# The order of GpSimd's gathers and scatter-adds in a mixture of experts: three gathers behind each of nine add groups, fifteen ahead of the first

## The chip, the cores and the metric

The kernel runs on one core of a Trainium2 chip. The metric is the device time of one execution in microseconds. A core has five engines, each with a program of its own: TensorE (PE, matrix multiplication; PEld is its weight load), VectorE (DVE), ScalarE (ACT), GpSimd (POOL) and SyncE (SP), which here only issues transfers. They wait for each other through semaphores. Transfers run on 16 DMA engines.

## The reference

One layer: a state-space mixer, then a mixture of experts, each behind a layer norm and with a residual. 4096 tokens of 512 numbers. The change lies in the experts:

```
x = L0_attn_u
x = x + mixer(layernorm(x))          # projection, convolution, chunked scan, gate, projection
x = x + experts(layernorm(x))

logits = x @ gate_w.T                # 12 experts, each token goes to the best 2
rw, sel = top_k(softmax(logits), 2); rw = rw / rw.sum(-1)
for each expert e:                   # at most cap = 427 tokens
    tok, slot = the first cap tokens (in order) that chose e
    xs = x[tok]
    h  = silu((xs @ w1.T) * (xs @ w3.T)) @ w2.T
    out[tok] += h * rw[tok, slot]
```

## The kernel before

The first five sixths of the program are the mixer: 16 blocks of 256 tokens, whose normed rows (512 numbers and 4 of routing) are written to a buffer in HBM, `normed`, and whose sum with the residual goes to `out`. None of that is touched.

Then come the experts, 12 in turn, each with up to 432 token rows (`ROWS`), in four pieces (`CT = 4`): three of 128 rows and one of 48.

- GpSimd **gathers** the rows of an expert from `normed` by indirect DMA: three gathers of 128 rows into `XS[r]` (line 1455), and for even experts a fourth one into `XL` (line 1460), which brings the last 48 rows of this expert and of the next. So an even expert has 4 gathers and an odd one 3: 42 in all. There are four sets of buffers (`HELD = 4`), `r = e % 4`.
- TensorE transposes an expert's rows when all its gathers have landed (`turn`, line 1528), multiplies by the first layers (`up`, line 1540) and by the second one (`down`, lines 1560 and 1561). Its order is written out by hand: `turn(e)`, the first quarter of `up(e)`, `down(e - 1)`, the rest of `up(e)`. So the second layer of an expert stands behind the transposes of the next.
- ScalarE and VectorE scale the four pieces of `down` with the routing weights into `YS[r]` (lines 1624 and 1765). VectorE also writes the list of target rows (`TO`, line 1737, semaphore `v_to`) and splits the weights of the next expert (line 1741).
- GpSimd **adds** the scaled rows to `out` by four indirect DMAs that accumulate (`add`, line 1468). Two experts may add to the same row, so GpSimd waits until the four have landed (`added`) before it issues the next expert's adds.
- SyncE loads each expert's weights (lines 1421 and 1424) as soon as VectorE has split those of two experts before.

GpSimd's program sets the order of gathers and adds. Before, gathers go by whole experts: those of experts 0 to 4 (18) ahead of the first add, then in a loop over experts `add(e - 4)`, all gathers of expert `e + 1`, `added(e - 4)`, until the gathers have run out; the last five add groups stand alone. A gather waits for the index list (`v_ix`) and, since its buffer is used again, for the expert that had it: for TensorE's transposes (`p_turn`) and VectorE's reading of the routing columns (`v_to`). The gather into `XL` waits for the same of one expert later. All waits of a transfer stand ahead of it in GpSimd's program, and hold up everything behind it.

Of the kernel before, what the change touches and what calls it, by code (L numbers as in the profile page):

```python
# [28 lines left out]
DC = DM // P  # L29
# [7 lines left out]
EXPERTS, FF, TOPK = 12, 64, 2  # L37
CAP = -(-TOK * 5 // (EXPERTS * 4))
CAPP = 512
CT = CAPP // P  # L40
# [1278 lines left out]
def experts(nc, tab, w13, w2, xn_d, out_d, SH, TOP, REV):  # L1319
# [10 lines left out]
    HELD = 4  # L1330
# [4 lines left out]
    with ctx:  # L1335
# [3 lines left out]
        def sem(name):  # L1339
            return ctx.enter_context(nc.semaphore(name))  # L1340
# [46 lines left out]
        v_ix, v_to, p_turn, a_xt, v_xt, p_h, a_h3, v_hp, a_ht, a_hs, v_hs, a_w2, v_w2, a_w13, v_w13, p_down, a_down, v_down = (  # L1387
            sem(x) for x in "v_ix v_to p_turn a_xt v_xt p_h a_h3 v_hp a_ht a_hs v_hs a_w2 v_w2 a_w13 v_w13 p_down a_down v_down".split())
        g_carried = sem("g_carried")
# [3 lines left out]
        def at(eng, s, value):  # L1393

            if not (isinstance(value, int) and value <= 0):
                eng.wait_ge(s, value)

        def known(n):
            return isinstance(n, int)
# [16 lines left out]
        @block.sync  # L1416
        def _(sp):
            def weights(e, r, m):
                b = r % 2
                at(sp, v_w13, e - 1)  # L1420
                sp.dma_start(W13[b][:, :, :], w13[bass.ds(e, 1), :, :].rearrange("o (c p) f -> p (o c) f", p=P)).then_inc(d_wt[r], 16)
                at(sp, v_w2, e - 1)
                for k in range(2):
                    sp.dma_start(W2[b][k * FF:(k + 1) * FF, :], w2[bass.ds(e, 1), :, :].rearrange("o f d -> (o f) d")).then_inc(d_wt[r], 16)

            weights(0, 0, 0)
            weights(1, 1, 0)
            sp.wait_ge(v_side, 1)
            for s in range(BATCH):
                t = slice((s + 1) * (NT // BATCH) - Q, (s + 1) * (NT // BATCH))  # L1430
                sp.dma_start(side_of(xn_d, t), SH[:, t, :]).then_inc(d_side, 16)
            for e in range(2, HELD):
                weights(e, e, 0)
            with sp.Fori(1, EXPERTS // HELD) as i:
                for r in range(HELD):
                    weights(i * HELD + r, r, i)

        @block.gpsimd
        def _(pool):

            pool.wait_ge(v_piece, 1)
            for k in range(0, N2, 2 * PART):
                t = slice(k, k + 2 * PART)
                pool.tensor_tensor(VALS[:, t, :].rearrange("p t (q e) -> p t q e", q=CT),  # L1444
                                   PIECE[:, t, :].rearrange("p t (q o) -> p t q o", o=1).to_broadcast([P, 2 * PART, CT, EXPERTS]),
                                   NUMBERS[:, t, :].rearrange("p t (o e) -> p t o e", o=1).to_broadcast([P, 2 * PART, CT, EXPERTS]),
                                   ALU.mult).then_inc(g_vals, 1)

            def gather(e, r):
                pool.wait_ge(v_ix, e + 1)  # L1450
                at(pool, p_turn, (e - HELD + 1) * DC)
                at(pool, v_to, e - HELD + 1)
                pool.sem_inc(g_carried, 1)
                for q in range(CT - 1):
                    pool.indirect_dma_start(XS[r][:, q, :], None, xn_d, bass.IndirectOffsetOnAxis(ap=IX[r][:, q:q + 1], axis=0)).then_inc(d_xs[r], 16)  # L1455
                if r % 2 == 0:
                    at(pool, p_turn, (e - HELD + 2) * DC)
                    at(pool, v_to, e - HELD + 2)
                    pool.sem_inc(g_carried, 1)
                    pool.indirect_dma_start(XL[r // 2][:, :], None, xn_d, bass.IndirectOffsetOnAxis(ap=IXL[r // 2][:, 0:1], axis=0)).then_inc(d_xs[r], 16)  # L1460

            def add(e, r):

                pool.wait_ge(a_down, (e + 1) * 2)
                pool.wait_ge(v_down, (e + 1) * 2)
                pool.sem_inc(g_carried, 1)  # L1466
                for q in range(CT):
                    pool.indirect_dma_start(out_d, bass.IndirectOffsetOnAxis(ap=TO[r][0:WIDTH[q], q:q + 1], axis=0), YS[r][0:WIDTH[q], q, :], None,  # L1468
                                            compute_op=ALU.add).then_inc(d_ys[r], 16)

            def added(r, m):

                pool.wait_ge(d_ys[r], (m + 1) * (16 * CT))

            def expert(e, r, m):

                if not (known(e) and e < HELD):
                    add(e - HELD, r)
                if not (known(e) and e == EXPERTS - 1):
                    gather(e + 1, (r + 1) % HELD)  # L1480
                if not (known(e) and e < HELD):
                    added(r, m - 1)

            pool.wait_ge(d_side, BATCH * 16)
            gather(0, 0)
            for e in range(HELD):
                expert(e, e, 0)
            with pool.Fori(1, EXPERTS // HELD - 1) as i:
                for r in range(HELD):
                    expert(i * HELD + r, r, i)  # L1490
            for e in range(EXPERTS - HELD, EXPERTS):
                expert(e, e % HELD, e // HELD)
            for e in range(EXPERTS - HELD, EXPERTS):
                add(e, e % HELD)
                added(e % HELD, e // HELD)

        @block.tensor
# [339 lines left out]
```

## Time and profile before

| | |
|---|---|
| median of 3 runs | 1143.94 us (1143.16 to 1144.69) |
| the profiled execution | 1144.8 us, span 1143.0 us |
| busy: PE / PEld / DVE / ACT / POOL | 1004.7 / 904.2 / 864.2 / 651.4 / 363.5 us |
| DMA | 71.29 MB, mean 62 GB/s |
| first gather, first add, last add (POOL timeline) | 969.12, 997.70, 1132.49 us |
| 48 adds, line 1468 | 73.7 us, 1536 ns each |
| 36 gathers, line 1455; 6 gathers, line 1460 | 36.6 us, 1016 ns each; 5.8 us, 969 ns each |

All times count from the start of the span. The busy shares of the whole span tell of the mixer; the experts begin at about 950. A gather or add counts as busy on POOL only while GpSimd writes its descriptors; the transfer itself lands later and is seen in the landing times and in the DMA share.

### The profile page before, as it was taken

How to read it: one execution, taken by the hardware profiler on the slowest of the kernel's cores; microseconds unless marked ns; L12 is line 12 of the kernel's file. 1: busy time of each engine (PE TensorE's matmuls, PEld its weight loads, DVE VectorE, ACT ScalarE, POOL GpSimd, SP SyncE). 2: the span in 40 equal slices, each digit the busy share in tenths (PEclk: the TensorE clock that was granted, in tenths of full speed). 3: DMA queues.
4: the chain of work that ended last, by engine and by line, in shares of the span. 5: the costliest groups of instructions: out<-in, count | busy, mean ns of one | idle time of the engine just before them, and what ended most of it. 6: DMA issues, size and time to landing. Idle time of an engine off the chain costs nothing. (4 is left out here: it accounts for less than half of the span.)

```text
span 1143.0 us, 20831 instructions
## 1 busy us (share of the span) xinstructions
PE 1004.7 (88%) x7477; PEld 904.2 (79%) x7477; DVE 864.2 (76%) x2207; ACT 651.4 (57%) x1568; POOL 363.5 (32%) x278
## 2 busy tenths in 40 slices
PE   5689999999999999999999999999999763787730
PEld 5679999999989899999999989999999553565520
DVE  6878878787979797979797979797877657585620
ACT  5746575756666666566666566665756323564520
POOL 1121413131313131313132232313131412678854
PEclk9889999999999999999999999999999875797865
DMA  8010201010101011111111110102010141799864
GB/s 265 22 37 2 74 19 57 20 57 19 57 19 57 35 42 38 39 38 38 38 39 42 34 56 20 63 12 75 1 57 1 39 107 47 210 212 185 170 91 62
DMA packets 47269, 71.29 MB, mean 62 GB/s; under 512 B 12144, under 2 KB 19056, under 8 KB 47152
## 3 DMA queue, kind: packets, MB, share of 16 engines
q1 hardware_dynamic: 37856, 48.46, 13.1%
q0 software_dynamic: 9312, 21.52, 10.3%
q8 instruction: 59, 0.97, 0.3%
q14 instruction: 42, 0.34, 0.1%
HBM read 42.51 MB, written 28.51 MB: 62 GB/s over the span
## 5 line engine op out<-in xcount | busy, mean ns | idle before, releaser
L401 PE MATMUL bank<-uL,WH 128*128 128x256 f32 x1088 | 319.3, 293 | 10.3 <-ACT XC L726 9.5
L401 PE MATMUL bank<-uH,WL 128*128 128x256 f32 x1088 | 308.2, 283 | 0.0
L401 PE MATMUL bank<-uH,WH 128*128 128x256 f32 x1088 | 307.5, 283 | 0.0
L401 PEld LDWEIGHTS bank<-uL,WH 128*128 128x128 f32 x1088 | 207.1, 190 | 20.3 <-issue 7.8
L1050 DVE SCALAR_TENSOR_TENSOR XC<-RAW,CW,XC 128x256 f32<-128x256 f32 x384 | 217.4, 631 | 0.0
L401 PEld LDWEIGHTS bank<-uH,WL 128*128 128x128 f32 x1088 | 207.2, 190 | 2.0
L401 PEld LDWEIGHTS bank<-uH,WH 128*128 128x128 f32 x1088 | 206.8, 190 | 0.0
L718 ACT COPY RAW<-bank 128x256 f32<-128x256 f32 x144 | 54.3, 377 | 146.2 <-DVE XC L1050 94.5
L373 POOL TENSOR_TENSOR XC<-XC 128x512 f32<-128x512 f32 x48 | 62.0, 1293 | 216.7 <-ACT XC L780 214.4
L593 PE MATMUL bank<-OL,GH 128*128 128x512 f32 x256 | 104.2, 407 | 0.0
L593 PE MATMUL bank<-OH,GH 128*128 128x512 f32 x256 | 101.3, 396 | 0.0
L593 PE MATMUL bank<-OH,GL 128*128 128x512 f32 x256 | 101.2, 395 | 0.0
L357 POOL TENSOR_TENSOR M<-M,CBM 128x512 f32<-128x512 f32 x64 | 83.8, 1329 | 52.3 <-ACT M L752 52.3
L347 POOL TENSOR_TENSOR AH<-A1H,TAB 128x1024 fp32r<-128x1024 f32 x15 | 29.2, 1949 | 207.4 <-PE bank L521 207.4
L744 ACT ACTIVATE SZ<-bank 128x256 f32<-128x256 f32 x128 | 48.1, 376 | 73.6 <-PE bank L401 72.7
L1171 DVE TENSOR_TENSOR GL<-XC,GH 128x512 fp32r<-128x512 f32 x64 | 44.1, 688 | 53.5 <-ACT GH L776 53.5
L1468 POOL DMA_INDIRECT out<-YS,TO x48 | 73.7, 1536 | 31.0 <-issue 16.7
L726 ACT ACTIVATE XC<-bank,CB_,CW 128x256 f32<-128x256 f32 x128 | 74.2, 580 | 0.0
L364 POOL COPY S<-SN 128x512 f32<-128x512 f32 x16 | 13.3, 832 | 184.0 <-PE bank L568 184.0
L1161 DVE SCALAR_TENSOR_TENSOR XC<-XC,DSK,bank 128x256 f32<-128x256 f32 x128 | 55.3, 473 | 16.3 <-PE bank L568 16.3
L559 PE MATMUL bank<-M,XD 128*128 128x128 f32 x512 | 62.5, 275 | 3.1 <-POOL M L357 2.0
L559 PEld LDWEIGHTS bank<-M,XD 128*128 128x128 f32 x512 | 59.8, 192 | 3.5 <-POOL M L357 2.3
(236 smaller groups left out, 2209.0 us busy)
## 6 DMA issues: line engine op xcount, KB each, us to landing
U<-u SPq DMA_DIRECT2D x16, 512.0 KB, 3.7
X<-u SPq DMA_DIRECT2D x16, 512.0 KB, 3.7
out<-X SPq DMA_DIRECT2D x16, 512.0 KB, 2.8
normed<-XN SPq DMA_DIRECT2D x16, 512.0 KB, 2.8
W<-w SPq DMA_DIRECT2D x12, 256.0 KB, 3.9
W<-w SPq DMA_DIRECT2D x24, 128.0 KB, 4.8
XC<-w_in SPq DMA_DIRECT2D x2, 512.0 KB, 6.1
XD<-w_in SPq DMA_DIRECT2D x2, 512.0 KB, 7.8
```

What stands on the lines that cost most here:

```text
L357: pool.tensor_tensor(part, part, CBM[:, s // 2, :].rearrange("p (o l) -> p o l", o=1).to_broadcast([P, 4, P]), ALU.mult).then_inc(g_m, 1)
L373: pool.tensor_tensor(XC[b][:, two(0), :], XC[b][:, two(0), :], XC[b][:, two(g), :], ALU.add).then_inc(g_part, 1)
L401: mm = nc.tensor.matmul(out, w[:, c, wcols], x[:, c, ucols], start=k == 0, stop=k == 3 * DC - 1)
L559: nc.tensor.matmul(HB[s][:, k * BT + q * P:k * BT + (q + 1) * P], XD[:, q, h * P:(h + 1) * P], M[:, q, h, :], start=k == 0 and q == 0, sto ...
L593: mm = nc.tensor.matmul(LB[q][:, :], x[g % 2][:, k, t], w[:, h, :], start=g == 0 and k == 0 and i == 0, stop=g == 3 and k == 1 and i == 2)
L718: nc.scalar.copy(RAW[:, ring(c), 3:3 + BT], src).then_inc(a_raw, 1)
L726: nc.scalar.activation(dst, src, ACT.Identity, bias=CB_[:, c:c + 1], scale=CW[:, c, 3:4]).then_inc(a_piece, 1)
L744: nc.scalar.activation(SZ[:, GATE[k], :], IP[(NX + k + 1) % 2][:, 0:BT], ACT.Silu).then_inc(a_piece, 1)
L1050: op = nc.vector.scalar_tensor_tensor(dst, RAW[:, ring(c), k:k + BT], CW[:, c, k:k + 1], dst, ALU.mult, ALU.add)
L1161: op = nc.vector.scalar_tensor_tensor(XC[b][:, h, :], XC[b][:, h, :], DSK[:, h:h + 1], HB[g][:, k * BT:(k + 1) * BT], ALU.mult, ALU.add)
L1171: nc.vector.tensor_tensor(GL[g % 2][:, :, :], XC[b][:, two(g), :], GH[g % 2][:, :, :].bitcast(F32), ALU.subtract).then_inc(v_gl, 1)
L1468: pool.indirect_dma_start(out_d, bass.IndirectOffsetOnAxis(ap=TO[r][0:WIDTH[q], q:q + 1], axis=0), YS[r][0:WIDTH[q], q, :], None, compute_ ...
```

## The change

`gather(e, r)`, which issued all gathers of an expert, becomes `gather(e, q)`, which issues one of them. The waits for the expert's index list and buffer stand ahead of its first, those for `XL` ahead of its fourth. All 42 are put in a list; the first 15 are issued ahead of all adds, and then three behind each of the first nine add groups, ahead of the wait for its landing. The loops are written out.

```diff
-            def gather(e, r):
-                pool.wait_ge(v_ix, e + 1)
-                at(pool, p_turn, (e - HELD + 1) * DC)
-                at(pool, v_to, e - HELD + 1)
-                pool.sem_inc(g_carried, 1)
-                for q in range(CT - 1):
+            def gather(e, q):
+
+                r = e % HELD
+                if q == 0:
+                    pool.wait_ge(v_ix, e + 1)
+                    at(pool, p_turn, (e - HELD + 1) * DC)
+                    at(pool, v_to, e - HELD + 1)
+                    pool.sem_inc(g_carried, 1)
+                if q < CT - 1:
                     pool.indirect_dma_start(XS[r][:, q, :], None, xn_d, bass.IndirectOffsetOnAxis(ap=IX[r][:, q:q + 1], axis=0)).then_inc(d_xs[r], 16)
-                if r % 2 == 0:
+                else:
                     at(pool, p_turn, (e - HELD + 2) * DC)
                     at(pool, v_to, e - HELD + 2)
                     pool.sem_inc(g_carried, 1)
...
-            def expert(e, r, m):
-
-                if not (known(e) and e < HELD):
-                    add(e - HELD, r)
-                if not (known(e) and e == EXPERTS - 1):
-                    gather(e + 1, (r + 1) % HELD)
-                if not (known(e) and e < HELD):
-                    added(r, m - 1)
+            BETWEEN = 3
+            gathers = [(e, q) for e in range(EXPERTS) for q in range(CT - e % 2)]
+            first = len(gathers) - BETWEEN * (EXPERTS - 3)

             pool.wait_ge(d_side, BATCH * 16)
-            gather(0, 0)
-            for e in range(HELD):
-                expert(e, e, 0)
-            with pool.Fori(1, EXPERTS // HELD - 1) as i:
-                for r in range(HELD):
-                    expert(i * HELD + r, r, i)
-            for e in range(EXPERTS - HELD, EXPERTS):
-                expert(e, e % HELD, e // HELD)
-            for e in range(EXPERTS - HELD, EXPERTS):
+            for e, q in gathers[:first]:
+                gather(e, q)
+            for e in range(EXPERTS):
                 add(e, e % HELD)
+                for o, q in gathers[first + e * BETWEEN:first + (e + 1) * BETWEEN]:
+                    gather(o, q)
                 added(e % HELD, e // HELD)
```

GpSimd ahead of the first adds, before, with the waits in brackets; `XS0` and `XL0` here hold expert 4, `YS0` expert 0:

```order
L1455 DMA XS3<-normed,IX3 128x516 [waits v_ix]
L1455 DMA XS3<-normed,IX3 128x516 x2
L1455 DMA XS0<-normed,IX0 128x516 [waits v_to,v_ix,p_turn]
L1455 DMA XS0<-normed,IX0 128x516 x2
L1460 DMA XL0<-normed,IXL0 112x516 [waits p_turn,v_to]
L1488 UNCONDITIONAL_BRANCH
L1468 DMA out<-YS0,TO0 4608x512 [waits a_down,v_down]
L1468 DMA out<-YS0,TO0 4608x512 x3
```

The same place in the changed kernel:

```order
L1458 DMA XS3<-normed,IX3 128x516 [waits v_ix]
L1458 DMA XS3<-normed,IX3 128x516 x2
L1458 DMA XS0<-normed,IX0 128x516 [waits v_to,v_ix,p_turn]
L1471 DMA out<-YS0,TO0 4608x512 [waits a_down,v_down]
L1471 DMA out<-YS0,TO0 4608x512 x3
L1458 DMA XS0<-normed,IX0 128x516 x2
L1463 DMA XL0<-normed,IXL0 112x516 [waits p_turn,v_to]
L1471 DMA out<-YS1,TO1 4608x512 [waits v_down,d_ys0,a_down]
```

Of expert 4's gathers one stays ahead of the first adds, and three now stand behind them.

GpSimd at the end, before; the adds are those of experts 5 (`YS1`) to 11:

```order
L1455 DMA XS1<-normed,IX1 128x516 x3
L1468 DMA out<-YS1,TO1 4608x512 x4
L1455 DMA XS2<-normed,IX2 128x516 x3
L1460 DMA XL1<-normed,IXL1 112x516
L1468 DMA out<-YS2,TO2 4608x512 x4
L1455 DMA XS3<-normed,IX3 128x516 x3
L1468 DMA out<-YS3,TO3 4608x512 x4
L1468 DMA out<-YS0,TO0 4608x512 x4
L1468 DMA out<-YS1,TO1 4608x512 x4
L1468 DMA out<-YS2,TO2 4608x512 x4
L1468 DMA out<-YS3,TO3 4608x512 x4
```

And in the changed kernel, from the adds of expert 7 (`YS3`) on:

```order
L1471 DMA out<-YS3,TO3 4608x512 x4
L1458 DMA XS2<-normed,IX2 128x516 x2
L1463 DMA XL1<-normed,IXL1 112x516
L1471 DMA out<-YS0,TO0 4608x512 x4
L1458 DMA XS3<-normed,IX3 128x516 x3
L1471 DMA out<-YS1,TO1 4608x512 x4
L1471 DMA out<-YS2,TO2 4608x512 x4
L1471 DMA out<-YS3,TO3 4608x512 x4
```

The last gathers of expert 11 (`XS3`) moved from behind the adds of expert 6 to behind those of expert 8, and those that complete expert 10 from behind the adds of expert 5 to behind those of expert 7. In between, the places of the last gather of experts 5 to 9 are: behind adds 1 (third of three), 3 (first), 4 (first), 5 (second) and 6 (second).

## Rows read from the trace of the kernel before

**Rows 1.** The page, chain that ended last: share of the span by line.

```profile
POOL out L1468 4%; DMA out<-YS,TO 3%; POOL XS L1455 1%; PE ebank L1528 1%; PE ebank L1540 1%; POOL VALS L1444 0%; DMA XL<-normed,IXL 0%; DMA XS<-normed,IX 0%; PE ebank L1560 0%; POOL XL L1460 0%; PE ebank L1561 0%; DVE HP L1755 0%; ACT H L1609 0%; DVE TO L1737 0%; POOLq L1466 0%
```

**Rows 2.** Timeline, POOL: start, length in us, instruction, idle before and its releaser.

```profile
989.06 1.08 POOL L1455 DMA_INDIRECT XS<-normed,IX  x1 [2.10 <-PE ebank L1528]
...
996.25 1.14 POOL L1460 DMA_INDIRECT XL<-normed,IXL  x1 [3.60 <-issue]
997.70 1.62 POOL L1468 DMA_INDIRECT out<-YS,TO  x1 [0.31 <-issue]
...
1009.76 1.62 POOL L1468 DMA_INDIRECT out<-YS,TO  x1 [0.90 <-DMA out<-YS,TO]
...
1023.21 1.63 POOL L1468 DMA_INDIRECT out<-YS,TO  x1 [1.29 <-DMA out<-YS,TO]
...
1034.56 1.62 POOL L1468 DMA_INDIRECT out<-YS,TO  x1 [0.30 <-issue]
...
1047.09 1.62 POOL L1468 DMA_INDIRECT out<-YS,TO  x1 [0.30 <-DVE TO L1737]
...
1058.66 1.62 POOL L1468 DMA_INDIRECT out<-YS,TO  x1 [0.30 <-issue]
...
1071.74 1.63 POOL L1468 DMA_INDIRECT out<-YS,TO  x1 [0.30 <-issue]
...
1082.98 1.62 POOL L1468 DMA_INDIRECT out<-YS,TO  x1 [0.30 <-issue]
...
1093.88 1.55 POOL L1468 DMA_INDIRECT out<-YS,TO  x1 [3.84 <-DMA out<-YS,TO]
...
1126.89 1.57 POOL L1468 DMA_INDIRECT out<-YS,TO  x1 [4.50 <-issue]
```

**Rows 3.** Timeline, DVE: expert 0's scaled rows, expert 1's list of target rows.

```profile
990.98 1.44 DVE L1765 TENSOR_SCALAR YS<-ebank,WT 128x512 f32<-128x512 f32 x2
...
995.28 0.16 DVE L1737 COPY TO<-add_to 128x4 uint32<-128x4 uint32 x1
```

**Rows 4.** Timeline, POOL: first and third gather behind the adds at 1071.74.

```profile
1079.10 1.04 POOL L1455 DMA_INDIRECT XS<-normed,IX  x1 [0.30 <-issue]
...
1081.73 0.95 POOL L1455 DMA_INDIRECT XS<-normed,IX  x1 [0.30 <-issue]
```

**Rows 5.** Timelines, PE and DVE: transposes of experts 10, 11; scaled rows of 9, 10.

```profile
1074.01 0.60 PE L1528 MATMUL ebank<-U,XS 128*128 128x128 f32 x3 [4.26 <-DMA XL<-normed,IXL]
...
1085.55 0.54 PE L1528 MATMUL ebank<-U,XS 128*128 128x128 f32 x3 [1.59 <-DMA XS<-normed,IX]
...
1081.38 1.61 DVE L1765 TENSOR_SCALAR YS<-ebank,WT 128x512 f32<-128x512 f32 x2 [2.00 <-PE ebank L1561]
...
1091.07 0.74 DVE L1765 TENSOR_SCALAR YS<-ebank,WT 48x512 f32<-48x512 f32 x1 [0.21 <-PE ebank L1561]
```

**Rows 6.** Landings: gathers 1079:1082, 1041.95:1045; adds 1009.8:1016; weight loads, two and all from 997.7.

```profile
DMA to landing us min/median/max: 3.7/3.7/3.8
...
DMA to landing us min/median/max: 4.4/4.5/6.0
...
DMA to landing us min/median/max: 5.5/6.0/6.9
...
1015.11 0.38 SPq L1421 DMA_DIRECT2D W<-w  x1
...
1044.31 0.38 SPq L1421 DMA_DIRECT2D W<-w  x1
...
L1421 SPq DMA_DIRECT2D W<-w x7: 381/381/392, 1000.7 to 1062.3; - x7
```

**Rows 7.** Stretches: us, busy by engine, granted clock, DMA share, GB/s.

```profile
998.00:1035.00 37.00, 33.08 (x153) 24.21 (x152) 29.47 (x74) 24.57 (x48) 28.71 (x23) 0.91 0.97 199
...
1074.00:1081.00 7.00, 6.99 (x23) 5.00 (x24) 2.95 (x5) 3.47 (x7) 5.78 (x5) 0.53 0.98 126
1085.50:1092.00 6.50, 6.45 (x33) 4.83 (x34) 4.70 (x10) 4.15 (x8) 3.93 (x3) 1.00 0.96 127
```

## The prediction

> **What bounds the kernel now.** I read the chain that ended last first [rows 1]. It is spread over the whole program, but its largest single items are GpSimd's accumulating scatters (line 1468, "adds" below) and their landings, and they all lie in the last sixth of the span. So the second view is GpSimd's timeline from the first gather of expert 4 to the end [rows 2]: an add group (four scatters) starts at 997.70, and the next eleven follow without a free stretch until 1126.89. From there to the end of the span (1143.0) is 16.1 us: four scatters, their landing and the end of the program. I write A0 to A11 for the starts of the twelve groups. The time of this stage is A0, plus eleven periods, plus 16.1 us.
>
> The periods come in three kinds. With three gathers behind the adds they are A0-A1, A2-A3, A4-A5 and A6-A7: 12.06, 11.35, 11.57 and 11.24 us, mean 11.555. With four gathers they are A1-A2, A3-A4, A5-A6: 13.45, 12.53 and 13.08 us, mean 13.02. With none, A7 to A11 is 43.91 us, 10.98 each, and there GpSimd sits idle 3.84 us in front of an add group until the one before has landed [rows 2]. That is the point to see: a period with no gathers is hardly shorter than one with three, since the gathers stand in the time in which GpSimd would wait for the landing anyway. The fourth one no longer fits: it costs 13.02 - 11.555 = 1.47 us.
>
> TensorE is not the bound here: the program waits on it only through data. VectorE had scaled expert 9's last rows by 1082.99 [rows 5], when even expert 8's adds began only at 1093.88 [rows 2] and expert 9's a period later: over 20 us of slack.
>
> **The change, part by part.**
>
> 1. The first add group goes ahead of three gathers. Before it, GpSimd now issues 15 gathers, not 18. The fifteenth (expert 4's first) starts at 989.06, held by TensorE's transposes of expert 0 [rows 2]; all before it is as it was. Next stood two more gathers and one at 996.25, idle 3.60 us ahead of it. The view calls that "issue", but the code says what it waits for: v_to of expert 1, which VectorE wrote at 995.28 + 0.16 = 995.44 [rows 3]. Now the add comes next, and it waits for expert 0's scaled rows: VectorE ends them at 990.98 + 1.44 = 992.42 [rows 3]. From VectorE's end to GpSimd's start took 996.25 - 995.44 = 0.81 us there, and I take as much here. A0 becomes 993.23, which is **4.5 us earlier**. The gathers behind it then find their waits long fulfilled, so nothing of the 3.60 us comes back.
>
> 2. The periods. Now nine of them carry three gathers and two carry none: 9 x 11.555 + 2 x 10.98 = 104.0 + 22.0 = 126.0 us. Before, A0 to A11 took 129.2. That is **3.2 us less**: three periods lose a fourth gather, two empty ones take three gathers for 0.6 us each. The cover for these gathers is the landing of the adds; if it were gone, three issues would cost the distance from 1079.10 to 1082.98, 3.9 us a period [rows 2, 4].
>
> 3. What the moved gathers put at risk. TensorE runs expert e's second layer only after the transposes of expert e+1, so the adds of e wait for the gathers of e+1. Before, these came some four periods ahead; from expert 6 on they now come two ahead. Behind A6 the first gather starts 7.36 and the third 9.99 us after the adds; TensorE started on the data at 1085.55, 3.82 after the third's issue [rows 2, 4, 5]. From the start of the transposes to VectorE's last scaled row I read 1082.99 - 1074.01 = 8.98 us when the granted clock was 0.53 of full speed (mostly the 1.2 GHz level, after 4.26 us of idle) and 1091.81 - 1085.55 = 6.26 when it was 1.00 (2.4 GHz, after 1.59 us of idle) [rows 5, 7]. With 0.81 for the signal, a last gather in third place needs 9.99 + 3.82 + 8.98 + 0.81 = 23.6 us, in first place 21.0, in second 22.3. Two periods give 23.1. Adds 5 and 6 (first place) and 7 and 8 (second) are in time with quiet DMA engines; 9 and 10 (third) are 0.5 and, since an empty period follows, 1.1 us late at the slow clock and 2 us early at the fast one. The two clocks should alternate here, as they did before: a slow expert leaves TensorE little idle before the next. Of three gathers around the weight load at 1044.31 one landed in 6.0 us, where 3.7 is the quiet value [rows 6]; where that meets add 7 or 8, it is up to 1.5 us late. All fast gives 0, all slow with weight loads about 5. I take **2.0 us**, one late group of about 1 us at the end and one in the middle, by the quiet landing rows, as no weight load is left that late.
>
> Here a rule of the Trainium skill speaks against the change. The skill's page "DMA: Bandwidth & Descriptors", section "Rules for kernel authors", says to issue a transfer early, compute, and wait late; this change issues the later gathers two periods ahead in place of four. The trace agrees with the rule only where the wait ends last, and before it did not. The same page ("Anatomy of one DMA — SWDGE (gpsimd) path") fits a transfer as 2.0 us plus bytes over 436 GB/s, which for 128 x 516 x 4 bytes would be 2.6 us; by that estimate no group would be late and the sum 2 us lower. The rows show 3.7 us for it, and they decide.
>
> 4. The loops on GpSimd are written out: two register and branch instructions go, at nothing in either direction against 0.3 us gaps. SyncE's, TensorE's, ScalarE's and VectorE's programs are the same; SyncE's weight loads wait for VectorE and shift with the experts.
>
> Sum: -4.5 - 3.2 + 2.0 = **-5.7 us**. The profiled execution took 1144.8 (span 1143.0) and would take 1139.1; the median of the runs before is 1143.94, so I forecast **1138.2 us**.
>
> **The rivals.**
>
> *The adds' landing sets the period (DMA bound).* The DMA engines were 0.97 busy from 998 to 1035 [rows 7], and of the adds beside the weight load at 1015.11 one took 6.9 us to land [rows 6]. For it: the first period, with three gathers, was 12.06 and ended on an add's landing. Against: the other three ended on GpSimd's issue. Were all nine 12.06 and 1 us lost to late gathers: 993.23 + 108.5 + 1 + 22.0 + 16.1 = 1140.9 against 1143.0, that is 1141.8: within 0.2%. (I count 0.2%, 2.3 us, as what a measurement can tell from no change.) The skill's same page ("Issuing engines are not separate DMA queues") holds that transfers of all issuers share the 16 engines and interleave; the weight rows agree.
>
> *Slower: the weight loads meet the adds.* Before, seven loads fell in eleven periods and one of them, 5.35 us behind the adds' start, made its period 13.45 [rows 2, 6]. The loads follow VectorE, and VectorE now follows the gathers, so their place in the period is set by the same rhythm and could repeat. Seven periods of 13.45 and two of 11.24: 116.6 + 22.0 from 993.23, plus 16.1, is 1148.0 against 1143.0, that is **1149**. It decides from a mean period of 12.4 us. Against: six of the seven loads did not do that, and the last experts leave no loads.
>
> *Late gathers throughout.* This is the rule above as a mechanism here: slow clock and 6.0 us landings from A4 on make pairs of periods 23.2 (A4 to A6), 24.5 (to A8) and 25.8 us (to A10) long, 73.4 from A4 at 1039.5; A11 then is 1123.9, the gain 3.0, the time 1140.9. Against: the clock was full in every second case and weight loads end before expert 9.
>
> *The change doesn't bring A0 forward.* If the first add waited for something else until 997.70, 4.5 us go: 1142.7. Rows 3 speak against it.
>
> *Better.* Nine periods of 11.24, two of 10.90, none late: 993.23 + 101.2 + 21.8 + 16.1 = 1132.3 against 1143.0, that is 1133.2.
>
> **How the numbers follow.** My forecast (1134 to 1141) gets 0.65, better 0.08, DMA bound 0.09, late gathers 0.09, A0 unmoved 0.03, slower 0.06. Faster takes the first two, two thirds of late gathers and a little of DMA bound: 0.80. Same is the rest of those and A0 unmoved: 0.14. Slower: 0.06. The range leaves out the slower case and the lower half of better: 1133.5 to 1142.5.
>
> **What would show it.** In the changed profile: the first add near 993.3, in front of expert 4's second gather; nine spacings of 11.2 to 12.1 us, none near 13; the two last ones near 11; GpSimd idle ahead of adds 7, 9 or 10 on VectorE's or ScalarE's scaled rows, not over 2 us each; from A11 to the end 16.1. I am wrong if the mean of the nine is above 12, if groups wait over 2 us for rows, or if A0 stays.

## The result and the profile after

The changed kernel takes **1141.9 us** in the median, the kernel before 1144.28 us on the same chips: ratio **0.9978** (95% interval 0.9970 to 0.9986). That is 2.4 us faster. The sign is the one forecast, and the time lies inside the wide range (1133.5 to 1142.5). But it lies above the 1134 to 1141 that the forecast called its own, and less than half of the 5.7 us came. The profiled execution took 1142.07 us with a span of 1140.0, against 1144.8 and 1143.0 before.

GpSimd's timeline of the changed kernel answers to [rows 2] (start, length in us, instruction, idle time before it and its releaser; line 1471 are the adds, line 1458 the gathers into `XS`; of each add group the first row stands, and three gathers):

```profile
967.58 1.25 POOL L1458 DMA_INDIRECT XS<-normed,IX  x1 [4.93 <-issue]
...
987.39 1.07 POOL L1458 DMA_INDIRECT XS<-normed,IX  x1 [1.91 <-PE ebank L1524]
991.62 1.83 POOL L1471 DMA_INDIRECT out<-YS,TO  x1 [3.15 <-DVE YS L1761]
...
1004.46 1.62 POOL L1471 DMA_INDIRECT out<-YS,TO  x1 [1.57 <-ACT YS L1620]
...
1014.39 1.75 POOL L1458 DMA_INDIRECT XS<-normed,IX  x1 [0.30 <-issue]
1016.44 1.62 POOL L1471 DMA_INDIRECT out<-YS,TO  x1 [0.30 <-issue]
...
1027.68 1.62 POOL L1471 DMA_INDIRECT out<-YS,TO  x1 [0.30 <-issue]
...
1039.76 1.62 POOL L1471 DMA_INDIRECT out<-YS,TO  x1 [1.19 <-DMA out<-YS,TO]
...
1049.68 1.94 POOL L1458 DMA_INDIRECT XS<-normed,IX  x1 [0.30 <-DVE YS L1761]
1051.93 1.62 POOL L1471 DMA_INDIRECT out<-YS,TO  x1 [0.30 <-issue]
...
1063.95 1.62 POOL L1471 DMA_INDIRECT out<-YS,TO  x1 [0.94 <-DMA out<-YS,TO]
...
1077.04 1.77 POOL L1471 DMA_INDIRECT out<-YS,TO  x1 [2.17 <-DVE YS L1761]
...
1088.52 1.62 POOL L1471 DMA_INDIRECT out<-YS,TO  x1 [0.30 <-issue]
...
1101.81 1.77 POOL L1471 DMA_INDIRECT out<-YS,TO  x1 [2.32 <-DVE YS L1761]
...
1112.93 1.56 POOL L1471 DMA_INDIRECT out<-YS,TO  x1 [3.91 <-DMA out<-YS,TO]
...
1124.44 1.57 POOL L1471 DMA_INDIRECT out<-YS,TO  x1 [4.55 <-issue]
```

The differences of these starts are the periods A0-A1 to A10-A11. The last column says what stood in front of the group that ends the period; the load column says when behind the group's start a weight load began (line 1421).

| period | before: gathers, us | after: gathers, us | load after | after ended by |
|---|---|---|---|---|
| A0 | 3, 12.06 | 3, 12.84 | +7.4 | the last add's landing |
| A1 | 4, 13.45 | 3, 11.98 | +1.5, +10.4 | a gather of 1.75 us |
| A2 | 3, 11.35 | 3, 11.24 | none | issue |
| A3 | 4, 12.53 | 3, 12.08 | +3.1 | landing |
| A4 | 3, 11.57 | 3, 12.17 | +10.6 | a gather of 1.94 us |
| A5 | 4, 13.08 | 3, 12.02 | +6.2 | landing |
| A6 | 3, 11.24 | 3, 13.09 | +12.9 | expert 7's scaled rows |
| A7 | 0, 10.90 | 3, 11.48 | none | issue |
| A8 | 0, 10.87 | 3, 13.29 | none | expert 9's scaled rows |
| A9, A10 | 0, 22.14 | 0, 22.63 | none | idle time, as before |

(The 1.57 us ahead of 1004.46 is put down to ScalarE's rows, but the group started 0.86 us after the last add of the group before had landed, as it did behind the other landings.)

So the stage reads, with the forecast beside it: the first gather 1.5 us earlier (forecast 0; the code ahead of it is untouched, and its start lay between 966.7 and 969.1 in the profiles of all runs, the kernel before having the latest, so I count these 1.5 us as chance and not as an effect of the change); from there to A0 24.04 us in place of 28.58, **-4.5** (forecast -4.5); A0 to A11 132.8 in place of 129.2, **+3.6** (forecast -3.2 + 2.0 = -1.2); A11 to the end 15.6 in place of 16.1, -0.5 (forecast 0). The sum, -2.9, is the span's. What is missing against the forecast is 4.8 us between A0 and A11.

The landings of two add groups show what the loads do to them: the group at 991.62, with a load 7.4 us behind its start, and the quiet one at 1016.44 (line 1471, adds of each window):

```profile
L1471 POOL DMA_INDIRECT out<-YS,TO x4: 1379/1575/1827, 991.6 to 997.5; - x4
...
DMA to landing us min/median/max: 5.5/5.8/6.1
...
L1471 POOL DMA_INDIRECT out<-YS,TO x4: 1372/1568/1620, 1016.4 to 1022.1; - x4
...
DMA to landing us min/median/max: 4.7/5.4/5.7
```

The group's end is its last add, the one of 48 rows: it landed 6.1 us after its start in the first and 4.7 in the second.

The late groups show in TensorE's timeline, the answer to [rows 5]: the transposes of experts 8, 10 and 11.

```profile
1066.07 0.90 PE L1524 MATMUL ebank<-U,XS 128*128 128x128 f32 x3 [7.79 <-DMA XL<-normed,IXL]
...
1091.00 0.90 PE L1524 MATMUL ebank<-U,XS 128*128 128x128 f32 x3 [6.43 <-DMA XL<-normed,IXL]
...
1102.50 0.55 PE L1524 MATMUL ebank<-U,XS 128*128 128x128 f32 x3 [0.63 <-DMA XS<-normed,IX]
```

VectorE's last scaled rows behind the first two (48 rows, experts 7 and 9), and its splits of weights at two places:

```profile
1014.04 0.67 DVE L1737 TENSOR_TENSOR W13L<-W,W13H 128x512 fp32r<-128x512 f32 x1
1014.64 0.67 DVE L1741 TENSOR_TENSOR W2L<-W,W2H 128x512 fp32r<-128x512 f32 x1
...
1049.53 0.67 DVE L1737 TENSOR_TENSOR W13L<-W,W13H 128x512 fp32r<-128x512 f32 x1
1050.13 0.68 DVE L1741 TENSOR_TENSOR W2L<-W,W2H 128x512 fp32r<-128x512 f32 x1
...
1075.36 0.74 DVE L1761 TENSOR_SCALAR YS<-ebank,WT 48x512 f32<-48x512 f32 x1 [0.88 <-PE ebank L1557]
...
1100.14 0.74 DVE L1761 TENSOR_SCALAR YS<-ebank,WT 48x512 f32<-48x512 f32 x1 [0.72 <-PE ebank L1557]
```

And the stretches of experts 8 to 11 (columns as in [rows 7]; the eighth is the granted clock):

```profile
1066.00:1076.00 10.00, 9.93 (x30) 7.07 (x31) 4.34 (x7) 5.16 (x10) 7.34 (x6) 0.51 0.94 146
1077.00:1084.00 7.00, 7.00 (x36) 5.08 (x36) 6.13 (x15) 5.79 (x11) 6.05 (x4) 1.00 0.86 153
1091.00:1101.00 10.00, 10.00 (x33) 7.18 (x34) 4.57 (x8) 5.22 (x10) 6.96 (x6) 0.56 0.90 150
1102.50:1109.00 6.50, 6.50 (x33) 4.87 (x34) 5.46 (x13) 4.15 (x8) 5.58 (x4) 1.00 0.80 90
```

Experts 8 and 10, whose last gather stands in second and third place two periods ahead, find TensorE idle for 7.79 and 6.43 us; after that the clock is granted at 0.51 and 0.56, mostly the 1.2 GHz level. From the transposes to VectorE's last row it takes 1076.10 - 1066.07 = 10.03 us and 1100.88 - 1091.00 = 9.88 us. Experts 9 and 11 follow at once and run at 1.00, the 2.4 GHz level.

The landing of the gather into `XL` that completes each of the two differs (line 1463, issued at 1060.78 for expert 8 and at 1087.28 for expert 10):

```profile
DMA to landing us min/median/max: 5.2/5.2/5.2
...
DMA to landing us min/median/max: 3.6/3.6/3.6
```

The first was issued 2.7 us behind a weight load (1058.10), the second with none near.

### The profile page after: what moved, and what is told of

The parts are those of the page before. It is cut to its first block and busy times, and to the rows that moved or that the text cites. A ratio compares the mean times of both kernels' runs of the same rounds, so it can differ in the third digit from the quotient of the medians.

```text
span 1140.0 us, 20829 instructions
## 1 busy us (share of the span) xinstructions
PE 1007.6 (88%) x7477; PEld 905.5 (79%) x7477; DVE 863.9 (76%) x2207; ACT 651.4 (57%) x1568; POOL 365.1 (32%) x278
## 3 DMA queue, kind: packets, MB, share of 16 engines
q0 software_dynamic: 9312, 21.52, 10.4%
## 5 line engine op out<-in xcount | busy, mean ns | idle before, releaser
L401 PE MATMUL bank<-uL,WH 128*128 128x256 f32 x1088 | 318.7, 293 | 10.3 <-ACT XC L726 9.5
L1471 POOL DMA_INDIRECT out<-YS,TO x48 | 74.2, 1545 | 32.0 <-issue 16.1
L1524 PE MATMUL ebank<-U,XS 128*128 128x128 f32 x144 | 33.1, 351 | 42.1 <-DMA XL<-normed,IXL 35.5
```

The source lines that it names most:

```text
L401: mm = nc.tensor.matmul(out, w[:, c, wcols], x[:, c, ucols], start=k == 0, stop=k == 3 * DC - 1)
L1524: mm = nc.tensor.transpose(bank[c][:, q * P:q * P + WIDTH[q]], x, tab[part_of, L_ID + first:L_ID + first + WIDTH[q]])
```

## Experiments

The question is where the 4.8 us between A0 and A11 went. My first theory: 3.9 us of GpSimd's idle time is spent waiting for scaled rows at adds 7 and 9 (2.17 and 2.32 less the usual 0.30), where I had forecast 2.0; the rest goes to weight loads, which now all fall into three-gather periods. The rival for the second part: three gathers on GpSimd simply take longer than 11.555 us wherever they stand. All ratios are to the kernel before, in runs on the same chips (medians 1144.15 to 1144.48).

**Weight loads cut to 16 columns.** SyncE's loop of experts 4 to 11 in the changed kernel:

```diff
-                    weights(i * HELD + r, r, i)
+                    little(i * HELD + r, r)
```

where `little` loads columns 0 to 15 of `W13[b][:, 0, :]` and of `W2[b]`.

> The changed kernel, but the weights of experts 4 to 11 are loaded only in their first 16 columns (a part of the computation is left out; the loads keep their places and waits, and carry 1/8 or less of the bytes). In the changed kernel the nine periods with three gathers took 110.2 us, 11.24 to 13.29 each, of which 3.9 us were waits of adds 7 and 9 for scaled rows. Theory 'weight loads': the rest above 11.3 us a period is adds and gathers that land beside a weight load. Then no period ends on an add's landing any more, the nine take about 9 x 11.3 = 101.7 plus 2 to 3 us of waits for rows (add 7's wait falls from 1.9 to 0.5 us since expert 8's last gather lands in 3.7 us, not 5.2; add 9's stays at 2.0), and the time is some 6 us under the changed kernel's, about 1136. Rival 'DMA engines full': adds and gathers alone fill the engines. Then the periods stay near 11.8 and the time near 1141 to 1142.

Measured: 1136.64 us, ratio 0.9935 (0.9917 to 0.9952), about 5 us below the changed kernel. One period seems still to end on an add's landing (0.74 us of idle time ahead of the group at 1060.00, whose rows had long been scaled), against three after the change. The nine periods sum to 104.8 us (110.2 after), nearly the 9 x 11.555 = 104.0 of step 2. Of the 5.4 us, 2.8 are waits for scaled rows (1.1 are left of 3.9), since the gathers land sooner too, and 2.6 are the periods themselves. The traffic of the loads is what the changed kernel pays for.

The same cut in the kernel before:

> The kernel before, with the weights of experts 4 to 11 loaded only in their first 16 columns (left out as in e1). Theory 'weight loads, wherever they fall': before, five of the seven loads lay in the periods with four gathers, so these, not the three-gather ones, bore their cost. Then here the three-gather periods take about 11.3 us and the four-gather ones what GpSimd's issue takes, 7.36 + 4 x 1.29 = 12.5; eleven periods 4 x 11.3 + 3 x 12.5 + 43.9 = 126.6 against 129.2, and the time is 2.6 us under before, about 1141.6; less than the 5.3 us that e1 gained against the changed kernel, since no add waits for rows here. Rival 'loads cost only where few gathers stand' (the mean of 11.55 was GpSimd's own): no period changes by more than 0.3 us and the time stays near 1144.

Measured: 1143.92 us, ratio 1.0003 (0.9993 to 1.0012): nothing. My number fell, and the rival's time stood, though not its condition: A0 grew by 0.66 us, A6 by 0.40 and A1 by 0.36. The waits for a landing that ended A0 and A1 before are gone, but the four-gather periods stayed at 13.81, 12.71 and 13.21 us, since GpSimd's own descriptor writing grew: its adds and gathers in A1 took 11.37 us against 10.01 in the kernel before. Three adds show it, one in A0 and two in A1, which took 1.55 to 1.62 us at the same places before:

```profile
997.41 2.98 POOL L1476 DMA_INDIRECT out<-YS,TO  x1 [0.30 <-issue]
...
1008.20 2.01 POOL L1476 DMA_INDIRECT out<-YS,TO  x1 [0.30 <-issue]
...
1012.40 2.32 POOL L1476 DMA_INDIRECT out<-YS,TO  x1 [0.30 <-DVE YS L1773]
```

Each ran beside a subtraction on VectorE: the first and third beside the two that split weights (997.67 to 998.94 and 1012.01 to 1013.29), the second beside one of expert work (1008.11 to 1008.71). Why they grew here is open: in the kernel before, the split began at the same distance, 0.26 us, behind the start of the same add of A0, and that add took 1.58 us.

**Loads held back.** The full loads of experts 5 to 11, but each only when the add group of five experts before has landed:

```diff
-            with sp.Fori(1, EXPERTS // HELD) as i:
-                for r in range(HELD):
-                    weights(i * HELD + r, r, i)
+            for e in range(HELD, EXPERTS):
+                if e > HELD:
+                    sp.wait_ge(d_ys[(e - 5) % HELD], ((e - 5) // HELD + 1) * (16 * CT))
+                weights(e, e % HELD, e // HELD)
```

> The changed kernel (15 ahead), with SyncE issuing the weights of expert e (5 to 11) only when the adds of expert e - 5 have landed. With 17 ahead this brought the eight three-gather periods from 11.85 to 11.50 us in the mean. Theory 'a load that meets the last adds of a group lengthens a period': no period here ends on an add's landing; apart from waits for rows the nine take 11.5 each, 2.8 us less than in the changed kernel. The loads now run beside the gathers, so the waits of adds 7 and 9 may stay or grow by 1 to 2 us in all: 1139 to 1141. Rival 'the bytes cost the same wherever they fall': 1141.9.

Measured: 1138.82 us, ratio 0.9958 (0.9939 to 0.9976). The loads now begin behind the last add's landing, at +10 to +13 us of a period, and no period ends on a landing by more than 0.05 us. The nine sum to 107.2; without 2.2 + 1.9 us of waiting for rows, which stay (below, GpSimd's timeline), their mean is 11.47 us. So with the same bytes, which now travel beside the next group's first adds (they land 3.0 to 4.4 us after they begin) and no longer beside a group's last one, a three-gather period is as short as step 2 assumed: the last adds of the nine landed in 4.0 to 5.0 us. That tells the meeting of loads and last adds apart from the rival, by which three gathers would take long anywhere. The splits move with the loads, so this run alone does not part the two; with the next one it does.

```profile
1073.06 1.77 POOL L1472 DMA_INDIRECT out<-YS,TO  x1 [2.46 <-DVE YS L1762]
...
1097.46 1.81 POOL L1472 DMA_INDIRECT out<-YS,TO  x1 [2.17 <-DVE YS L1762]
```

**VectorE's splits cut.** Two periods after the change, A1 and A4, ended on a third gather that took 1.75 and 1.94 us to issue where 0.95 is usual. In both cases VectorE was in the two subtractions that split weights, and the gather ended 0.83 and 0.81 us after the second of them (1015.31 and 1050.81). From expert 2 on (the lines are shortened):

```diff
-    tensor_tensor(W13L[b][:, :, :], W13[b][:, :, :], W13H[b][:, :, :], subtract)
+    tensor_tensor(W13L[b][:, :, 0:16], W13[b][:, :, 0:16], W13H[b][:, :, 0:16], subtract)
-    tensor_tensor(W2L[b][:, :], W2[b][:, :], W2H[b][:, :], subtract)
+    tensor_tensor(W2L[b][:, 0:64], W2[b][:, 0:64], W2H[b][:, 0:64], subtract)
```

> The changed kernel, but VectorE's split of the weights of experts 2 to 11 (lines 1737 and 1741) covers 64 columns of 512 (a part of the computation is left out). In the changed kernel three of GpSimd's issues stood out: the adds at 991.62 (1.83 us, 1.57 is usual) and the gathers at 1014.39 and 1049.68 (1.75 and 1.94, 0.95 is usual), each while VectorE made this split. Theory 'the split holds up GpSimd's descriptor writing': no gather takes over 1.4 us, the periods A1-A2 and A4-A5 fall from 12.0 and 12.2 to 11.3, and the time falls by 1.5 to 2, to about 1140. Rival 'the weight transfer's issue by SyncE holds it up' (it comes in the same microsecond): the long gathers stay, 1141.9.

Measured: 1139.99 us, ratio 0.9967 (0.9958 to 0.9977), 1.9 us below the changed kernel. The gathers among the adds (line 1458, minimum, median and maximum length in ns), in the changed kernel:

```profile
L1458 POOL DMA_INDIRECT XS<-normed,IX x23: 944/977/1942, 999.2 to 1098.5; - x23
```

and with the short subtractions:

```profile
L1458 POOL DMA_INDIRECT XS<-normed,IX x23: 942/974/1032, 998.8 to 1097.0; - x23
```

The long issues are gone, though SyncE still issued a weight load beside the third gathers of A1 and A4 (at +10.5 and +10.3 us), so the rival fell. But the periods hardly gained: A1 and A4 now end on a landing, at 12.12 and 11.62 us, A3 and A5 grew to 12.47 and 12.27, and without the waits for rows the nine have a mean of 11.73 us against 11.81. The time came mostly from the rows: VectorE, with less to do, had them ready sooner, and the idle time ahead of adds 7 and 9 fell to 1.58 and 1.18 us. So the long gathers alone do not make the periods long: with them gone, landings ended six of the nine. The Trainium skill, page "SBUF — State Buffer", section "Who interferes with whom", says that a VectorE instruction with two SBUF inputs contends with a GpSimd instruction that reads SBUF; its section "Summary: rules for kernel authors" adds that the second of the two to issue is blocked until the first finishes. The subtraction has two such inputs and the gather reads its index list there; the rows agree with both. Seven more gathers, of 1.71 to 2.08 us, in the runs with 14, 16, 17 and 18 ahead and with the filler (below) ended 0.82 to 0.84 us behind the second subtraction too. That it is the reading of the index list which is held up is argued and not shown.

**The number of gathers ahead.** If the waits at adds 7 and 9 are the price of the late places, one or two gathers more ahead of the first add move every later one forward by a place, and one fewer moves it back. The only edit is the number. With 18 the first add stays behind expert 4's four gathers as in the kernel before, so that run is also the spreading alone:

```diff
-            first = len(gathers) - BETWEEN * (EXPERTS - 3)
+            first = 17
```

and the same with 18, 16 and 14; the expression removed gives 15.

> The changed kernel with 17 gathers ahead of the first adds, not 15: expert 4's second and third are issued in the time in which GpSimd waits for expert 0's scaled rows (3.15 us idle there), and everything behind the adds moves up by two places. Theory 'late gathers': the adds start as early as in the changed kernel (24.0 us after the first gather), adds 7 and 9 no longer wait for rows, 3.9 us go, and the time is about 1138. Rival 'the two waits only hide a wait for the landing': the periods stay as long because the adds' landing ends them; then at most 1 us goes, about 1141. If the two gathers do not fit into the idle time, the adds start up to 1 us later.

> One part of the change alone: 18 gathers ahead of the first adds as before, and then three behind each of the first eight. The first adds should start 28.6 us after the first gather, as before. By the prediction's step 2 the eleven periods take 8 x 11.555 + 3 x 10.98 = 125.4 us against 129.2, and the time is 3.8 us under that of before, about 1140.5. By theory 'weight loads' (a period of three gathers takes what it took in the changed kernel without the waits for rows, 11.81 us): 8 x 11.81 + 3 x 10.98 = 127.4, 1.8 us under before, about 1142.5. By theory 'late gathers' no add waits for rows here, since every gather stands one period earlier.

> The changed kernel with 16 gathers ahead of the first adds (one more), so each later gather moves up by one place. Theory 'late gathers', by its sum (place of the last gather + 3.7 us to land + 10.0 from the transposes to the scaled rows at the slow clock + 0.9): expert 8's last gather comes first behind add 5 (7.4, ready at 22.0 of two periods of 23.6) and expert 10's second behind add 7 (8.7, ready at 23.3 of 23.1 to 23.6), so add 7 waits for nothing and add 9 for less than 0.7 us; 3 to 3.9 us go and the time is 1138 to 1139, between that with 15 (1141.9) and that with 17 (1136.9). Rival 'the gain with 17 comes from something else than the waits for rows': no step between, 1141 to 1142 or 1137.

> The changed kernel with 14 gathers ahead (one fewer): each later gather one place later; expert 10's last one now comes behind add 8 and expert 11's behind add 9. The adds should start as early as with 15, since GpSimd stood idle there. Theory 'late gathers': add 9 follows add 8 only 7.4 + 3.7 + 9.9 + 0.9 = 21.9 us later (13.3 with 15 ahead), add 10 follows add 9 as late (11.1 with 15), add 7 loses about another 1 us: together 19 to 21 us more, about 1162. Rival 'the transposes of the next expert do not hold the adds' (they wait for their own expert's gathers only): at most 1 to 2 us more, about 1143.

| gathers ahead of the first add | us | ratio (95%) | first gather to A0 | waits for scaled rows |
|---|---|---|---|---|
| 14 | 1161.6 | 1.0154 (1.0131 to 1.0176) | 23.82 | four, 1.14 to 12.80 us |
| 15 (the change) | 1141.9 | 0.9978 (0.9970 to 0.9986) | 24.04 | 2.17 and 2.32 us |
| 16 | 1136.58 | 0.9934 (0.9912 to 0.9957) | 23.47 | none |
| 17 | 1136.85 | 0.9935 (0.9922 to 0.9948) | 23.77 | none |
| 18 | 1142.57 | 0.9983 (0.9972 to 0.9993) | 28.21 | none |

16 and 17 are both about 5 us better than the change; my numbers for 16 (1138 to 1139) and for 17 (1138) were too high by 1 to 2 us. With 14 (1162) and, by theory 'weight loads', with 18 (1142.5) they were met; the 1140.5 that step 2 gave for 18 was not. GpSimd's timeline with 17 ahead shows why the two more cost nothing in front of the first add, and that the groups of experts 7 and 9 no longer wait for rows:

```profile
987.31 1.07 POOL L1458 DMA_INDIRECT XS<-normed,IX  x1 [1.62 <-PE ebank L1524]
988.69 0.95 POOL L1458 DMA_INDIRECT XS<-normed,IX  x1 [0.30 <-issue]
989.94 0.94 POOL L1458 DMA_INDIRECT XS<-normed,IX  x1 [0.30 <-issue]
991.53 1.84 POOL L1471 DMA_INDIRECT out<-YS,TO  x1 [0.64 <-issue]
...
1075.04 1.62 POOL L1471 DMA_INDIRECT out<-YS,TO  x1 [0.34 <-issue]
...
1097.01 1.58 POOL L1471 DMA_INDIRECT out<-YS,TO  x1 [2.36 <-DMA out<-YS,TO]
```

The gathers at 988.69 and 989.94 stand in the 3.15 us in which GpSimd waited for expert 0's rows after the change. With 18, the one that waits for `v_to` of expert 1 is among them, and A0 is back where it was. In the profile with 18, five adds and gathers beside VectorE's subtractions took 1.93 to 2.98 us, together 3.9 us more than usual, while the waits for a landing came to 1.9 us: there GpSimd's own issue lengthens the periods more than the landings do.

With 14, the last gather of expert 10 falls behind add 8, one period ahead of the group that needs it. The groups of experts 7, 9 and 10 wait (that of expert 5 had 1.14 us of idle time):

```profile
1078.19 1.88 POOL L1471 DMA_INDIRECT out<-YS,TO  x1 [3.53 <-DVE YS L1761]
...
1111.70 1.77 POOL L1471 DMA_INDIRECT out<-YS,TO  x1 [11.03 <-DVE YS L1761]
...
1133.02 1.58 POOL L1471 DMA_INDIRECT out<-YS,TO  x1 [12.80 <-DVE YS L1761]
```

The change stands one place ahead of a cliff of 20 us. The Trainium skill, page "DMA: Bandwidth & Descriptors", section "Rules for kernel authors", says to issue a transfer early and to wait for it late. From 14 to 16 ahead the table agrees; 18 ahead, 5.7 us slower than 17, shows the other side, where the gather moved forward brings its own wait (for `v_to`) ahead of the first add.

**The earlier first add alone.** 15 ahead, then the gathers by whole experts as before:

```diff
-                for o, q in gathers[first + e * BETWEEN:first + (e + 1) * BETWEEN]:
-                    gather(o, q)
+                for o, q in gathers[first:]:
+                    if o == e + 5 or (e == 0 and o == 4):
+                        gather(o, q)
```

> The other part alone: the first adds go ahead of expert 4's last three gathers, and behind the adds gathers go by whole experts as before (six behind the first adds: expert 4's three and expert 5's). The first adds should start 24.0 us after the first gather. If the early start were worth its 4.5 us whatever follows, the time is about 1139.8. By the view that the stage is GpSimd's issue and three gathers more in the first period cost 3 x 1.29 us less the idle time there, the first period is 15.2 us in place of 12.06, 3.1 of the 4.5 us are given back, and the time is about 1142.9.

Measured: 1143.48 us, ratio 0.9994 (0.9984 to 1.0004). The first add came 22.81 us after the first gather, and almost nothing of that is left at the end: the first period now carries six gathers and takes 15.82 us in place of 12.06. Against the 1144.21 us of the kernel before on that chip, spreading alone (18 ahead, above) gave 1.6 us and the earlier add alone 0.7, which its interval can't tell from nothing; both together, the change gives 2.4.

**TensorE kept busy.** Filler matmuls, which write a bank that the next work overwrites, behind experts 7 and 9, so that the clock should stay up for experts 8 and 10 (the matmul's access patterns are shortened):

```diff
-            over_experts(pe, expert)
+            FILL = {7: 30, 9: 25}
+            for e in range(EXPERTS):
+                expert(e, e % HELD, e // HELD)
+                for _ in range(FILL.get(e, 0)):
+                    nc.tensor.matmul(bank[0][:, 0:half * EXPERTS], NEGR, HOT[:, 0:half, :], start=True, stop=True)
```

> The changed kernel; TensorE alone gets idle-time work: 30 matmuls of 128 x 384 on constant tiles behind expert 7 and 25 behind expert 9, into a bank that is free there (its loop is written out for that). In the changed kernel TensorE stood idle 7.8 and 6.4 us ahead of the transposes of experts 8 and 10, and from there to VectorE's last scaled row took 10.0 and 9.9 us at a granted clock near 0.55, where 6.3 was seen at full clock. Theory 'late gathers at the slow clock': with the clock kept up these take about 6.3, adds 7 and 9 no longer wait for rows, and up to 3.9 us go: about 1138. Rival 'late gathers at any clock': the waits stay, near 1142.

Measured: 1140.81 us, ratio 0.9968 (0.9952 to 0.9984), not clearly apart from the changed kernel. Half of it worked. TensorE's timeline (the filler and the first transposes of expert 8, then those of expert 10):

```profile
1058.83 5.37 PE L1570 MATMUL ebank<-HOT,NEGR 128*128 128x384 f32 x30
...
1065.08 0.55 PE L1524 MATMUL ebank<-U,XS 128*128 128x128 f32 x3 [0.87 <-DMA XL<-normed,IXL]
...
1088.88 0.56 PE L1524 MATMUL ebank<-U,XS 128*128 128x128 f32 x3 [1.43 <-DMA XL<-normed,IXL]
...
1091.39 0.90 PE L1524 MATMUL ebank<-U,XS 128*128 128x128 f32 x3
```

and GpSimd's, the groups of experts 7 and 9:

```profile
1073.06 1.62 POOL L1471 DMA_INDIRECT out<-YS,TO  x1 [0.30 <-issue]
...
1098.92 1.77 POOL L1471 DMA_INDIRECT out<-YS,TO  x1 [3.37 <-DVE YS L1765]
```

Expert 8's chain from transposes to scaled rows took 6.25 us, 1065.08 to 1071.33, in place of 10.03, and expert 7's adds did not wait, though the gather into `XL` of expert 8 took 5.9 us to land. For expert 10 the gather into `XL` took 5.4 us to land, and the clock fell to the lower level soon after its transposes had begun (0.56 us for three at 1088.88, 0.90 at 1091.39), so GpSimd sat idle for 3.37 us ahead of expert 9's adds.

**Both remedies.** 17 ahead, and the loads held back as above (the two diffs together):

> The kernel with 17 gathers ahead, and SyncE issues the weights of expert e (5 to 11) only when the adds of expert e - 5 have landed, so that a load starts beside gathers and the next group's first adds. With 17 ahead four periods took 12.25 to 12.5, three of them with a load 0.5 to 3.3 us behind the adds' start or 8 to 10.7. Theory 'a load hurts where it meets the last adds of a group': the last adds land in 4.8 us or less, the four periods come to 11.3 to 11.8, and 2 to 4 us go: 1133 to 1135. Rival 'it hurts wherever it falls': same as with 17 ahead, 1136.9. Rival 'the experts then wait for their weights': slower than 1136.9.

Measured: 1135.94 us, ratio 0.9932 (0.9919 to 0.9945). The first eight periods have a mean of 11.50 us (11.85 with 17 ahead alone), one of them ends on a landing, by 0.22 us, and none waits for rows; A8 to A11 takes 11.24, 11.60 and 11.55. The periods shortened as the theory said, but its 1133 to 1135 was missed by 1 us. It is the lowest median, but 16 or 17 ahead alone are not clearly apart from it: 1 us or less.

## Where the prediction was right and where it failed

Two terms of the sum failed, both in size: the three-gather period of step 2 (11.555 us taken, 11.81 measured without the waits for rows) and the late gathers of step 3 (2.0 us taken, 3.9 measured). With 0.7 us of the two empty periods they are the 4.8 us missing between A0 and A11; 2.4 us were gained where 5.7 were forecast. By the prediction's own conditions it was wrong: the mean of the nine, 110.19 / 9 = 12.24 us with the waits in it, was above 12, and groups stood idle for 2.17 and 2.32 us ahead of their rows.

**Step 1, the first add: right.** -4.5 us forecast, -4.54 measured from the first gather on; the first add stands in front of expert 4's second gather and waits for VectorE's rows, as said. What the step did not see is that the idle time in front of it (3.15 us) has room for two gathers, which take nothing there; one of them gives 5 us later.

**Step 2, the periods: its term was mis-sized.** I took 11.555 us, the mean of four three-gather periods, and bounded it by 11.2 to 12.1. Without the waits for rows the nine took (110.2 - 3.9) / 9 = 11.81, and with the spreading alone eight of them 12.04 on average, there in part from long issues. The fault lies in the sample: of the seven weight loads before, five began in the three four-gather periods and two in A0; the three other three-gather periods had none. After the change all seven begin in three-gather periods. Where a load meets the adds (at +3 to +7 us) the last add lands late and ends the period, 12.0 to 12.8 us; where the split that releases the load meets the third gather (a load at +10), the gather is long, 12.0 to 12.2 us. With the loads held back the mean is 11.47 and 11.50, and with short splits and the loads as they are 11.73, so the figure was right only for periods in which no load meets the last add. The two empty periods took 22.6 in place of 22.0. Together this is 2.3 + 0.7 = 3.0 of the missing 4.8 us.

**Step 3, the late gathers: mechanism right, size off, one place for another reason.** One group late in the middle and one at the end, adds 7 and 9; the two clocks alternate as forecast. But both waits were 1.9 and 2.0 us in place of about 1 each: 3.9 for 2.0, the other 1.9 of the missing 4.8. The chain at the slow clock took 10.0 and 9.9 us, not the 8.98 that I read before, where the first three transposes still took 0.60 us and not 0.90. At add 9, in third place, that is nearly all of it. At add 7, in second place, which step 3 had in time on quiet DMA engines, the landing weighs more: TensorE started 5.29 us after the last gather's issue, not 3.82. Step 3 took the quiet value "as no weight load is left that late", but the loads moved later too, and one stood at 1058.10. Putting either right is enough at add 7: with small loads (landing 3.6 us, granted clock 0.57) and with the filler (landing 5.9 us, granted clock 1.00) it did not wait. Removing both waits by 16 ahead gave 5.3 us in the medians; in the profiles 3.4 us of it lie between A0 and A11 and 0.6 ahead of A0, the rest outside the stage.

**Step 4 and the end:** the loops cost nothing that shows, and A11 to the end took 15.6 where 16.1 stood.

**The rivals.** "The adds' landing sets the period" gave 1141.8, which is nearly the time measured, but by luck: it holds in three of nine periods, two others end on a long gather and two on late rows. "Late gathers throughout" gave 73.4 us from A4 to A10, and 73.2 were measured, by luck as well: only adds 7 and 9 waited for rows, and every second expert ran at full clock. "The weight loads meet the adds" named what the loads do, but with a price (13.45 us a period) that came with the fourth gather; without it such a period took up to 12.84 after the change. That A0 would not move is excluded.

What stays open: why GpSimd's adds grew in the kernel before when its loads were cut, so that nothing was gained there; and why the clock fell at expert 10 in spite of the filler.

## What to carry to other kernels

A period's mean is a price only for periods with the same traffic beside them: look at which transfers fall into the sample, and whether they still will after the change. When work of an in-order engine is moved later, count for each consumer the place of its last transfer and the chain behind it at the slower clock; here one place decided about 5 us in one direction and 20 in the other. And fill an idle stretch in front of a wait with issues whose own waits are already fulfilled.

## What the runs showed of the hardware

Writing the descriptors of a gather into `XS` took GpSimd 0.95 us as a rule, but 1.75 and 1.94 beside VectorE's subtractions of two 128x512 operands, and at most 1.03 when these were cut. In the changed kernel a group's last add, of 48 rows, landed in 5.5 to 6.1 us in the three periods in which a load met it and in 4.3 to 4.9 in the others. And in the run with the filler the granted clock at expert 10 was 0.93 in the first 1.4 us of the transposes (1088.88 to 1090.28) and 0.51 in the next 6.8 (1090.29 to 1097.05), though TensorE had idled for only 1.43 us behind 4.5 us of filler.
